# Expert weight loads and row transposes kept apart by semaphores in a fused attention and mixture-of-experts kernel, with four other edits

## The chip, the cores and the metric

One Trainium2 chip, eight cores. Each core computes one batch element of 4096 tokens with 1024 features; nothing passes between the cores. The metric is the device time in microseconds of the slowest core, from the start of its execution to its end. Each core has a matrix engine (PE), a vector engine (DVE), a scalar engine (ACT), a general engine (POOL), a synchronization engine (SP) that here only issues DMAs, and 16 DMA engines that all queues of the core share.

## The reference, cut to what matters

Two layers on `x` of 8 x 4096 x 1024. The first is an additive attention whose two global vectors make each token's work independent of the others; the second is a feed-forward layer with one shared expert and six routed experts, of which each token takes two.

```python
xn = layernorm(x)
q, k, v = xn @ Wq, xn @ Wk, xn @ Wv
gq = sum(q * softmax(q * S), tokens)
p = gq * k
gk = sum(p * softmax(p * S), tokens)
x1 = x + q + (gk * v) @ Wr
t = layernorm(x1)
w, idx = top2(sigmoid(t @ gate_w.T));  w = w / (sum(w) + 1e-8)
y = sum over e of ge[:, e] * ((silu(t @ ew1[e].T) * (t @ ew3[e].T)) @ ew2[e].T)
z = (silu(t @ fc1.T) * (t @ fc2.T)) @ fc3.T
out = x1 + y + z
```

## The kernel before, in words

The program is written out by hand for each engine; every wait is a semaphore written in the source, so the order of the work is the order of the loops on each engine.

**Start and attention.** SP loads the first four input tiles `xr` (128 tokens each), POOL loads the gate weights, then `wq` in four pieces. PE computes q for 32 tiles (L637), then k (L662), then folds Wv, Wr and the global vector into one matrix `wp` (L682, L691).

**Shared part.** For each tile PE computes x1 (L707), ACT normalizes it into a bf16 row tile `ln2` (`norm`), SP stores that tile in DRAM (`row_store`, to `ln_rows`), and PE transposes it back into the big `xT` buffer (L720). The first LEAD = 6 tiles are done ahead (the lead-in); the others are fillers in eight slabs of 512 tokens, in which PE computes the shared expert (L792, L804, L841). In `ln2` there are two buffers in turn, so tile n waits until the store of tile n-2 has landed. POOL meanwhile issues copies of expert weights from f32 to bf16 in DRAM, twelve in all (`copy13` of 4096 KB and `copy2` of 2048 KB per expert, to `ew_bf`), and scatters the routing lists; SP reads the finished list back (`lst`), and DVE needs it.

**Routed part.** The tokens of each expert are gathered in tiles of 128, 69 tile places in all (NTILE), served by three weight streams A, B, C, each with its own weight buffers (`wA`, `wB`, `wC`; in the profile's rows the 1/3 pair and the 2 have one name). `ORDER = [0, 1] * 3 + [0, 1, 2] * 17 + [0, 2] * 6` gives the stream of each tile. For tile n:

- POOL gathers 128 rows by index (`g_rows`, L534, `g<-ln_rows`), five tiles ahead;
- SP turns them by a DMA transpose into `gt` (`g_turn`, L329), four tiles ahead;
- PE does layer 1 (L872, 32 matmuls), ACT and DVE make `hr` from it (L1418, L1240), SP turns it into `ht` (`h_turn`, L338), PE does layer 2 (L886, 16 matmuls) three tiles later, ACT scales it into `yb` (L1411), and POOL adds it to the output rows in DRAM (`y_scatter`, L547);
- POOL loads the weights for the stream's next tile (`load13`, L508, once layer 1 has read them; `load2`, L516, once layer 2 has). Both are indirect loads. Where the next tile belongs to the same expert, all indices lie out of bounds and nothing is moved (below: an empty load); only where the expert changes are rows moved (a real load of 4096 KB or 2048 KB). Which tiles these are depends on the routing.

POOL's order in the loop is g_rows(n+5), load13, load2, y_scatter(n-4); each scatter waits until the one before it has landed. SP's is g_turn(n+4), h_turn(n). No semaphore ties SP's turns to POOL's weight loads.

Of the kernel before, what the change touches and what calls it, by code (L numbers as in the profile page):

```python
# [7 lines left out]
F32 = mybir.dt.float32  # L8
# [28 lines left out]
def build_program():  # L37
# [33 lines left out]
    with es:  # L71
# [32 lines left out]
        wA13, wA2, ht2, yb2, gt2, gt3, g3, gt4, gt5 = overlay([  # L104
            ("wA13", 2 * NC_K * DM, BF16), ("wA2", NC_K * DM, BF16),
            ("ht2", DM, BF16), ("yb2", DM, F32), ("gt2", DM, BF16), ("gt3", DM, BF16),
# [11 lines left out]
        hr0, hr1, hr2, hr3, g0, g1, g2, lst = overlay([  # L118
            ("hr0", DM, BF16), ("hr1", DM, BF16), ("hr2", DM, BF16), ("hr3", DM, BF16),
# [22 lines left out]
                    ("endc", 8, F32), ("selj", LCOL, F32), ("self", 2, F32)]  # L142
        (sW0, sW1, ln20, ln21, hb, s0, s1, ft0, ft1, ft2, ft3, widx, tidx, tw, nti,
# [11 lines left out]
        ln2 = [ln20, ln21]  # L155
# [56 lines left out]
        s_l2 = [sem(f"s_lrow{i}") for i in range(2)]  # L212
        s_w13 = [sem(f"s_wone{i}") for i in range(3)]
# [41 lines left out]
        tile_of = lambda n: FIRST[ORDER[n]] + step_of[n]  # L255
        first_of_stream = [ORDER.index(k) for k in range(3)]
        gt_landed = lambda n: 16 * (len(range(n % 6, n + 1, 6)) - (n % 6 < PE_TURN))

        with nc.Block() as block:

            @block.sync
            def _(y):
                y.dma_start(out=cst[:], in_=cst_in).then_inc(s_cst, 16)
                for i in range(4):
                    y.dma_start(out=xr[i][:], in_=x_in[i*128:(i+1)*128, :]
                                ).then_inc(s_x[i], 16)
# [23 lines left out]
                def row_store(n):  # L290
                    y.wait_ge(s_norm, n + 1)
                    y.dma_start(out=rows_hbm[n*128:(n+1)*128, :], in_=ln2[n % 2][:]
                                ).then_inc(s_l2[n % 2], 16)
# [46 lines left out]

                g_turn(3)
                for n in range(NTILE):
                    if n + 4 < NTILE:
                        g_turn(n + 4)
                    h_turn(n)

            @block.gpsimd
            def _(g):
                g.dma_start(out=gw_v[:, :, 0:8],
                            in_=gwt_in.rearrange("(c p) f -> p c f", p=128)  # L350
                            ).then_inc(s_gw, 16)
# [35 lines left out]
                for k in range(5, 8):  # L387
                    xt_group(k)
                g.memset(zero[:], 0.0).then_inc(s_zero, 1)
# [26 lines left out]
                for j in range(NT):  # L416
# [14 lines left out]
                    if c in (2, 4, 6):  # L431
# [82 lines left out]
                def load2(n):  # L514
# [6 lines left out]

                later = lambda n: next((m for m in range(n + 1, NTILE)
                                        if ORDER[m] == ORDER[n]), None)
# [33 lines left out]
                for p in range(2):  # L557
                    g.wait_ge(s_l2[p], 16 * (NT // 2))
# [30 lines left out]
                for n in range(NTILE - 3, NTILE):  # L589
                    if later(n) is not None:  # L590
                        g.wait_ge(t_ry, n + 1)
                        load2(later(n))
                for n in range(NTILE - 4, NTILE):
                    y_scatter(n)
# [3 lines left out]
            def _(t):  # L598
# [113 lines left out]
                def turn(n):  # L712
# [6 lines left out]
                    for c in range(NC_K):  # L719
                        ins = t.transpose(TB[:, c*128:(c+1)*128],  # L720
                                          ln2[n % 2][:, c*128:(c+1)*128], ident[:])
# [170 lines left out]
                for n in range(NTILE):  # L892
                    layer1(n)
                    if n >= 3:
                        layer2(n - 3)
                layer2(NTILE - 3)
                layer2(NTILE - 2)
                layer2(NTILE - 1)

            @block.vector  # L900
            def _(v):
# [330 lines left out]
                for n in range(NTILE):  # L1232
# [13 lines left out]
            def _(s_):  # L1246
# [81 lines left out]
                def norm(n):  # L1328
                    p = n % 2
                    s_.wait_ge(s_nb2, n + 1)  # L1330
                    if n >= 2:
                        s_.wait_ge(t_tr, n - 1)
                        s_.wait_ge(s_l2[p], 16 * (n // 2))
                    s_.activation(out=ln2[p][:], in_=slot(n)[:], func=AF.Identity,
# [58 lines left out]
                for n in range(PE_TURN):  # L1393
                    s_.wait_ge(t_tg, n + 1)
                    if n == 0:
                        s_.wait_ge(s_l2[0], 16 * (NT // 2))
                        s_.wait_ge(s_l2[1], 16 * (NT // 2))
# [4 lines left out]
                def y_scale(n):  # L1402
# [3 lines left out]
                    else:  # L1406
                        k = (0, 1)[n] if n < 2 else None
                        if k is not None:
# [77 lines left out]
```

## Time and profile before

| | |
|---|---|
| runs | 1873.18, 1660.94, 1740.68 us; median 1740.68 |
| profiled execution | 1645.64 us, span of its slowest core (core 5) 1644.1 us |
| spans of cores 0 to 7 | 1603.6, 1609.1, 1601.6, 1586.3, 1592.8, 1644.1, 1614.5, 1632.4 us |
| busy on core 5 | PE 1485.6 us (90%), DVE 586.7 (36%), ACT 423.3 (26%), POOL 546.8 (33%) |
| chain that ended last | PE 73%, DMA 17%, issue 3%, DVE 3% |
| DMA | 262.60 MB in 230928 packets, 168784 of them under 512 B |

The span runs from a core's first instruction to its last. PE is the busiest engine and its matmuls make most of the chain that ended last; 158.5 us of core 5's span are left in which PE has no matmul. On core 5 the first q matmul begins at 37.1 us, K at 172.8, the lead-in at 339, the slabs at 380, the routed part at 845.6; PE's last matmul ends at 1617.2.

### The profile page before, as it was taken

To read this page: it belongs to the slowest core of one execution; us is meant where nothing else is said; L and a number is where in the kernel's file an instruction comes from. 1 tells how busy PE (TensorE), PEld (TensorE's weight loads), DVE (VectorE), ACT (ScalarE), POOL (GpSimd) and SP (SyncE) were. 2 spreads that over 40 slices of the span, in tenths; PEclk is the share of its full clock that TensorE was granted. 3 is DMA by queue.
4 is the path that set the end of the run, shared out by engine and by line. 5 is a ranking of instruction groups with operands and counts; after the bars stand their busy time and mean duration, and the time that the engine had idled before them with its cause. 6 is when DMAs were issued, how large, how long until landed. Compare 5 with 4: busy or idle time off the path is not lost.

```text
span 1644.1 us, 22319 instructions; the slowest of 8 cores (1586.3 to 1644.1 us)
## 1 busy us (share of the span) xinstructions
PE 1485.6 (90%) x7417; PEld 676.4 (41%) x7417; DVE 586.7 (36%) x1324; ACT 423.3 (26%) x579; POOL 546.8 (33%) x577
## 2 busy tenths in 40 slices
PE   2999899869999999997988999999993999999992
PEld 0443444334444444443333444444441444444441
DVE  1777777543444444443522222222211122222110
ACT  1786355214222222121111222222220121122210
POOL 3114466201030222124222444444341354444422
PEclk9999999999999999998899999999997999999997
DMA  9995959996999855348299777997999998899944
GB/s 193 214 236 136 172 77 106 123 172 109 165 168 176 168 157 132 111 128 110 68 363 262 138 129 128 255 153 175 152 167 132 159 173 135 164 226 222 195 77 64
DMA packets 230928, 262.60 MB, mean 160 GB/s; under 512 B 168784, under 2 KB 169168, under 8 KB 228752
## 3 DMA queue, kind: packets, MB, share of 16 engines
q0 software_dynamic: 68640, 165.58, 58.3%
q1 hardware_dynamic: 162176, 95.59, 25.9%
q8 instruction: 62, 1.02, 0.3%
q14 instruction: 50, 0.41, 0.1%
HBM read 608.09 MB, written 100.14 MB: 431 GB/s over the span
## 4 chain that ended last, share of the span: by engine, by line
PE 73%; DMA 17%; issue 3%; DVE 3%; POOL 1%; another core or an unknown queue 1%; ACT 1%; SPq 0%; DVEq 0%; POOLq 0%; ACTq 0%
PE P L872 22%; PE P L886 11%; DMA out<-yb,tidx 9%; PE P L841 7%; PE P L792 7%; PE P L804 6%; PE P L707 6%; PE P L662 6%; PE P L637 4%; DMA wq_sb<-wq 2%; DMA ht<-hr 1%; DMA wA<-ew_bf,widx 1%; DMA out<-xsC 1%; PE P L691 1%
## 5 line engine op out<-in xcount | busy, mean ns | idle before, releaser
L1240 DVE TENSOR_TENSOR hr<-sR,P 128x1024 bf16<-128x1024 f32 x69 | 84.3, 1221 | 598.3 <-PE P L872 513.3
L1411 ACT ACTIVATE yb<-P,tw 128x1024 f32<-128x1024 f32 x69 | 76.9, 1114 | 445.8 <-PE P L886 337.3
L872 PE MATMUL P<-wC,gt 128*128 128x512 bf16 x736 | 164.1, 381 | 25.5 <-DMA wC<-ew_bf,widx 25.5
L872 PE MATMUL P<-wA,gt 128*128 128x512 bf16 x832 | 183.8, 379 | 2.3 <-DMA wA<-ew_bf,widx 2.3
L547 POOL DMA_INDIRECT out<-yb,tidx x69 | 111.4, 1615 | 167.2 <-DMA out<-yb,tidx 155.4
L872 PE MATMUL P<-wB,gt 128*128 128x512 bf16 x640 | 145.7, 387 | 11.9 <-DVE hr L1240 6.5
L841 PE MATMUL P<-fc,hb 128*128 128x512 bf16 x512 | 117.1, 386 | 14.5 <-DVE hb L1176 11.9
L637 PE MATMUL P<-wq_sb,xT 128*128 128x512 bf16 x512 | 119.5, 389 | 5.1 <-DVE w L946 2.8
L872 PEld LDWEIGHTS P<-wA,gt 128*128 128x128 bf16 x832 | 81.2, 98 | 100.7 <-issue 3.3
L792 PE MATMUL P<-xT,fc 128*128 128x512 bf16 x512 | 120.9, 379 | 1.8 <-ACT xT L1339 1.4
L804 PE MATMUL P<-xT,fc 128*128 128x512 bf16 x512 | 120.9, 379 | 0.0
L462 POOL TENSOR_SCALAR cols<-cols 128x1 f32<-128x1 f32 x32 | 5.9, 185 | 344.7 <-DVE cols L919 335.7
L872 PEld LDWEIGHTS P<-wC,gt 128*128 128x128 bf16 x736 | 72.3, 98 | 113.8 <-issue 28.1
L707 PE MATMUL P<-wp,xT 128*128 128x512 bf16 x512 | 117.5, 384 | 0.9 <-DVE wp L1015 0.9
L662 PE MATMUL P<-wk_sb,xT 128*128 128x512 bf16 x512 | 117.3, 383 | 0.0
L1418 ACT ACTIVATE sR<-P 128x1024 f32<-128x1024 f32 x69 | 70.6, 1024 | 178.5 <-PE P L872 124.7
L872 PEld LDWEIGHTS P<-wB,gt 128*128 128x128 bf16 x640 | 63.4, 99 | 91.1 <-issue 18.5
L886 PE MATMUL P<-wA,ht 128*128 128x512 bf16 x416 | 94.0, 379 | 3.9 <-issue 2.5
L1352 ACT ACTIVATE silu<-P 128x512 f32<-128x512 f32 x64 | 37.7, 591 | 209.2 <-PE P L792 200.7
L886 PE MATMUL P<-wC,ht 128*128 128x512 bf16 x368 | 83.2, 379 | 5.7 <-issue 2.9
L420 POOL TENSOR_TENSOR w<-p,e 128x1024 bf16<-128x1024 f32 x32 | 68.1, 2128 | 55.5 <-ACT e L1310 55.5
L534 POOL DMA_INDIRECT g<-ln_rows,tidx x69 | 68.8, 998 | 50.7 <-DVE tidx L1168 20.9
(175 smaller groups left out, 1736.6 us busy)
## 6 DMA issues: line engine op xcount, KB each, us to landing
ew_bf<-ew POOLq DMA_DIRECT2D x6, 4096.0 KB
xr<-x SPq DMA_DIRECT2D x32, 512.0 KB, 8.8
ew_bf<-ew POOLq DMA_DIRECT2D x6, 2048.0 KB
ln_rows<-ln SPq DMA_DIRECT2D x32, 256.0 KB
xT<-xt POOLq DMA_DIRECT2D x7, 1024.0 KB, 58.8
xsC<-x SPq DMA_DIRECT2D x10, 512.0 KB, 11.4
out<-xsC SPq DMA_DIRECT2D x10, 512.0 KB, 11.8
xsA<-x SPq DMA_DIRECT2D x8, 512.0 KB, 19.4
```

Source lines behind the costliest of these rows:

```text
L547: g.indirect_dma_start(out=out_hbm, out_offset=bass.IndirectOffsetOnAxis(ap=tidx[:, t:t+1], axis=0), in_=y_b[n % 3][:], in_offset=None, co ...
L637: ins = t.matmul(Pm[u % 3][:, h*512:(h+1)*512], xT_v[:, i, c, :], wq_v[:, c, h*512:(h+1)*512], start=(c == 0), stop=(c == NC_K - 1))
L662: ins = t.matmul(Pm[u % 3][:, h*512:(h+1)*512], xT_v[:, j, c, :], wk_v[:, c, h*512:(h+1)*512], start=(c == 0), stop=(c == NC_K - 1))
L707: ins = t.matmul(pb[:, h*512:(h+1)*512], xT_v[:, n, c, :], wp_v[:, c, h*512:(h+1)*512], start=(c == 0), stop=(c == NC_K - 1))
L792: ins = t.matmul(hbank(2 * (j % 2)), fc_v[0][:, c, j*128:(j+1)*128], xT_v[:, 4*s:4*s+4, c, :], start=(c == 0), stop=(c == NC_K - 1))
L804: ins = t.matmul(hbank(2 * (j % 2) + 1), fc_v[1][:, c, j*128:(j+1)*128], xT_v[:, 4*s:4*s+4, c, :], start=(c == 0), stop=(c == NC_K - 1))
L841: ins = t.matmul(hbank(k % 4), hb_v[:, j, tt*128:(tt+1)*128], fc_v[2][:, j, h*512:(h+1)*512], start=(j == 0), stop=(j == NC_K - 1))
L872: ins = t.matmul(Pm[m][:, h*512:(h+1)*512], gt_v[n % 6][:, c, :], w13_v[k][:, m, c, h*512:(h+1)*512], start=(c == 0), stop=(c == NC_K - 1))
L886: ins = t.matmul(Pm[2][:, h*512:(h+1)*512], ht_v[n % 4][:, j, :], w2_v[k][:, j, h*512:(h+1)*512], start=(j == 0), stop=(j == NC_K - 1))
L1240: v.tensor_tensor(out=hr_b[n % 4][:], in0=sR[:], in1=Pm[1][:], op=OP.mult).then_inc(s_hrow, 1)
L1411: s_.activation(out=y_b[n % 3][:], in_=Pm[2][:], func=AF.Copy, scale=tw[:, i:i+1]).then_inc(s_yev, 1)
L1418: s_.activation(out=sR[:], in_=Pm[0][:], func=AF.Silu).then_inc(s_rsilu, 1)
```

## The change

Five edits. Line numbers of the changed kernel are some 20 to 30 higher in the routed part (L329 becomes L350, L338 L359, L508 L538, L516 L546, L534 L561, L547 L574).

1. **Start**: only `xr[0]` goes ahead of `wq`; `xr[1]` to `xr[3]` wait until all of `wq` has landed, and the gate weights are loaded later.
2. **Lead-in**: six separate `ln2` buffers, each with its own semaphore, so that no `norm` of the six waits for a store.
3. **Copies**: two `copy13` beside K (three before), four in slabs 0 to 3; the six `copy2` two by two in slabs 3 to 5, none in slab 6.
4. **Buffers**: `hr0` and `hr1` move to memory that is free earlier; `yb2` takes their place.
5. **Routed part**: the distance from layer 1 to layer 2 is 3 tiles as before, but 2 from tile 62 and 1 from tile 66. POOL issues the scatter first, then the gather, then waits for both turns of SP's last round before it issues loads. SP waits for the landing of those loads before it issues the next two turns.

```diff
+        sWl0, sWl1, _l0, _l1, ln22, ln23, ln24, ln25 = overlay([
...
+        ln2_b = lambda n: [ln20, ln21, ln22, ln23, ln24, ln25][n if n < LEAD else n % 2]
...
+        lag = lambda n: 3 if n < 62 else 2 if n < 66 else 1
+        second = [[m for m in range(max(0, n - 1 - lag(n - 1) + 1), n - lag(n) + 1)]
+                  for n in range(NTILE)]
+        rest = list(range(second[-1][-1] + 1, NTILE))
...
+        loads13 = [[key(later(n))] if later(n) is not None else []
+                   for n in range(NTILE)]
+        loads2 = [[key(later(m)) for m in (second[n - 1] if n else [])
+                   if later(m) is not None] for n in range(NTILE)]
...
-                for i in range(4):
+                y.dma_start(out=xr[0][:], in_=x_in[0:128, :]).then_inc(s_x[0], 16)
+                y.wait_ge(s_wq[3], 16)
+                for i in range(1, 4):
...
+                def weights_landed(n):
+                    for k, st in loads13[n]:
+                        y.wait_ge(s_w13[k], 16 * (st + 1))
+                    for k, st in loads2[n]:
+                        y.wait_ge(s_w2[k], 16 * (st + 1))
+
+                y.wait_ge(s_w2[0], 16)
+                y.wait_ge(s_w2[1], 16)
                 g_turn(3)
+                g_turn(4)
                 for n in range(NTILE):
-                    if n + 4 < NTILE:
-                        g_turn(n + 4)
+                    weights_landed(n)
                     h_turn(n)
+                    if n + 5 < NTILE:
+                        g_turn(n + 5)
...
-                copy13(3)
                 for s in range(NSLAB):
                     for q, f in enumerate(fillers(s)):
                         ln2_scale(f)
-                        if q == 0:
-                            if s < 2:
-                                copy13(4 + s)
-                            else:
-                                copy2(s - 2)
+                        if q == 0 and s < 4:
+                            copy13(2 + s)
+                        if q == 0 and 3 <= s < 6:
+                            copy2(2 * s - 6)
+                        if q == 1 and 3 <= s < 6:
+                            copy2(2 * s - 5)
...
                     if s == NSLAB - 2:
-                        copy2(NE - 1)
...
                 for n in range(NTILE):
+                    for m in second[n - 1] if n else []:
+                        y_scatter(m)
                     if n + 5 < NTILE:
                         g_rows(n + 5)
+                    if n > 0:
+                        g.wait_ge(s_ht[(n - 1) % 4], 16 * ((n - 1) // 4 + 1))
+                    if 3 <= n + 4 < NTILE:
+                        g.wait_ge(s_gt[(n + 4) % 6], gt_landed(n + 4))
+                    g.wait_ge(t_r3, n + 1)
                     if later(n) is not None:
-                        g.wait_ge(t_r3, n + 1)
                         load13(later(n))
                     if n == 1:
                         g.wait_ge(t_h3, 8 * NSLAB)
                         load13(first_of_stream[2])
+                    for m in second[n - 1] if n else []:
+                        if later(m) is not None:
+                            g.wait_ge(t_ry, m + 1)
+                            load2(later(m))
                     if n == 3:
                         g.wait_ge(t_y, 8 * NSLAB)
                         load2(first_of_stream[2])
-                    if n >= 3 and later(n - 3) is not None:
-                        g.wait_ge(t_ry, n - 2)
-                        load2(later(n - 3))
-                    if n >= 4:
-                        y_scatter(n - 4)
...
+                    if s == 0 and j % 2 == 0:
+                        v.wait_ge(t_tr, 3 + j // 2)
+                        v.wait_ge(s_ld[2 + j // 2], 16)
...
-                    elif n == 0:
+                    elif n == 2:
                         v.wait_ge(s_os[7], 16 * slot_ix.count(7))
-                        v.wait_ge(s_os[6], 16 * slot_ix.count(6))
```

POOL's order at the first scatters. In the names, `out<-yb` is y_scatter, `g` the gather, `128x16384` load13, `128x8192` load2; in brackets stand the semaphores that a DMA's issue waits for (`s_gt`, `s_ht`: landing of a turn; `t_r3`, `t_ry`: layer 1 or 2 done on PE; `s_ys`: landing of the scatter before). Before:

```order
L508 DMA wA<-ew_bf,widx 128x16384 [waits t_r3]
L516 DMA wB<-ew_bf,widx 128x8192 [waits t_ry]
L547 DMA out<-yb,tidx 4224x1024 [waits s_yev,s_os0,s_os1,s_os2,s_os3,s_os4,s_os5,s_os6,s_os7,s_os8,s_os9,s_os10,s_os11,s_os12,s_os13]
L534 DMA g<-ln_rows,tidx 128x1024 [waits s_sel,s_gt0]
L508 DMA wB<-ew_bf,widx 128x16384 [waits t_r3]
L516 DMA wA<-ew_bf,widx 128x8192 [waits t_ry]
L547 DMA out<-yb,tidx 4224x1024 [waits s_yev,s_ys]
L534 DMA g<-ln_rows,tidx 128x1024 [waits s_sel,s_gt1]
```

After:

```order
L561 DMA g<-ln_rows,tidx 128x1024 [waits s_sel,s_gt5]
L538 DMA wA<-ew_bf,widx 128x16384 [waits s_ht3,s_gt2,t_r3]
L546 DMA wA<-ew_bf,widx 128x8192 [waits t_ry]
L574 DMA out<-yb,tidx 4224x1024 [waits s_yev,s_ys]
L561 DMA g<-ln_rows,tidx 128x1024 [waits s_sel,s_gt0]
L538 DMA wB<-ew_bf,widx 128x16384 [waits s_ht0,s_gt3,t_r3]
L546 DMA wB<-ew_bf,widx 128x8192 [waits t_ry]
L574 DMA out<-yb,tidx 4224x1024 [waits s_yev,s_ys]
```

The order within a round was gather, load13, load2, scatter. It is now scatter, gather, load13, load2, and load13 waits for the landing of an `ht` and a `gt`.

SP's order at the first turns of the routed part, before (`s_g`, `s_hrow`: the rows to be turned are there):

```order
L329 DMA_TRANSPOSE gt<-g 128x8x128 [waits s_g3,t_h3]
L329 DMA_TRANSPOSE gt<-g 128x8x128 [waits s_g0,t_h3]
L338 DMA_TRANSPOSE ht<-hr 128x8x128 [waits s_hrow,t_y]
L329 DMA_TRANSPOSE gt<-g 128x8x128 [waits s_g1,t_h3]
L338 DMA_TRANSPOSE ht<-hr 128x8x128 [waits s_hrow,t_y]
L329 DMA_TRANSPOSE gt<-g 128x8x128 [waits s_g2,t_r3]
```

After (`s_wone`, `s_wtwo`: landing of load13 and of load2, by stream):

```order
L350 DMA_TRANSPOSE gt<-g 128x8x128 [waits s_wtwo0,s_wtwo1,s_g3,t_h3]
L350 DMA_TRANSPOSE gt<-g 128x8x128 [waits s_g0,t_h3]
L359 DMA_TRANSPOSE ht<-hr 128x8x128 [waits s_wone0,s_hrow,t_y]
L350 DMA_TRANSPOSE gt<-g 128x8x128 [waits s_g1,t_h3]
L359 DMA_TRANSPOSE ht<-hr 128x8x128 [waits s_wone1,s_wone2,s_hrow,t_y]
L350 DMA_TRANSPOSE gt<-g 128x8x128 [waits s_g2,t_r3]
L359 DMA_TRANSPOSE ht<-hr 128x8x128 [waits s_wone0,s_hrow,t_y]
L350 DMA_TRANSPOSE gt<-g 128x8x128 [waits s_g3,t_r3]
L359 DMA_TRANSPOSE ht<-hr 128x8x128 [waits s_wone1,s_wtwo2,s_hrow,t_y]
L350 DMA_TRANSPOSE gt<-g 128x8x128 [waits s_g0,t_r3]
L359 DMA_TRANSPOSE ht<-hr 128x8x128 [waits s_wone0,s_wtwo0,s_hrow,t_ry]
```

Each round's `ht` now stands ahead of its `gt` and waits for the landing of the loads; the first `gt` of all waits for the first load2 of streams A and B.

## Rows read from the trace of the kernel before

**Rows 1.** Spans by core, and the mean granted clock of TensorE.
```profile
core 3: 1586.3 us, clock 0.982
core 5: 1644.1 us, clock 0.970
```

**Rows 2.** Waits of PE on core 5: waited for, us in total, times, longest.
```profile
PE P L604 <- DMA wq_sb<-wq: 27.4, 4, 19.3
PE P L872 <- DMA wC<-ew_bf,widx: 25.5, 1, 25.5
PE TB L720 <- ACT xT L1339: 13.4, 1, 13.4
PE P L841 <- DVE hb L1176: 11.9, 2, 11.0
PE P L872 <- DVE hr L1240: 6.5, 1, 6.5
PE pg L748 <- issue: 4.3, 1, 4.3
```

**Rows 3.** Chain of waits, core 5, up to the routed part: start us, us, what.
```profile
4.83 28.02 DMA wq_sb<-wq
...
352.50 16.86 DMA ln_rows<-ln
...
846.16 21.68 DMA out<-xsC
```

**Rows 4.** Timeline of PE, core 5: start, us, line, operation, count, idle before.
```profile
372.17 5.80 PE L707 MATMUL P<-wp,xT 128*128 128x512 bf16 x16
...
783.90 13.34 PE L841 MATMUL P<-fc,hb 128*128 128x512 bf16 x48 [10.96 <-DVE hb L1176]
```

**Rows 5.** Windows, core 5: length, busy (x instructions) by engine, PEclk, DMA share, GB/s.
```profile
1000.00:1100.00 100.00, 100.00 (x465) 45.36 (x464) 21.04 (x58) 20.27 (x19) 44.87 (x39) 1.00 0.93 191
1200.00:1300.00 100.00, 71.97 (x327) 31.97 (x325) 15.03 (x42) 15.87 (x15) 37.02 (x32) 0.88 1.08 143
```

**Rows 6.** Chain of waits, core 5, around 1240 us.
```profile
1237.04 40.02 DMA out<-yb,tidx
```

**Rows 7.** Timeline of POOL and SP, core 0, one undisturbed round.
```profile
1120.21 1.00 POOL L508 DMA_INDIRECT wC<-ew_bf,widx  x1 [2.71 <-PE P L872]
...
1120.97 1.23 SPq L338 DMA_TRANSPOSE ht<-hr  x1
...
1122.35 1.26 SPq L329 DMA_TRANSPOSE gt<-g  x1
...
1123.66 0.98 POOL L516 DMA_INDIRECT wC<-ew_bf,widx  x1 [2.44 <-PE P L886]
...
1124.95 1.62 POOL L547 DMA_INDIRECT out<-yb,tidx  x1 [0.30 <-issue]
```

**Rows 8.** DMA issues, core 2, 1143.6 to 1144.1 us: count, us to landing.
```profile
gt<-g SPq DMA_TRANSPOSE x1, 3.1
```

**Rows 9.** DMA issues, core 2, 1301.5 to 1302 us: count, us to landing.
```profile
out<-yb,tidx POOLq DMA_INDIRECT x1, 9.6
gt<-g SPq DMA_TRANSPOSE x1, 8.8
```

**Rows 10.** Timeline of POOL and SP, core 2, around the same two issues.
```profile
1300.84 1.62 POOL L547 DMA_INDIRECT out<-yb,tidx  x1 [0.30 <-issue]
...
1301.66 1.23 SPq L329 DMA_TRANSPOSE gt<-g  x1
```

**Rows 11.** Chain of waits, core 5, at one change of expert.
```profile
1504.55 14.28 DMA wA<-ew_bf,widx
```

**Rows 12.** Chain of waits, core 5, its last pieces.
```profile
1625.48 6.02 DMA out<-yb,tidx
...
1632.25 1.55 POOL out L547
```

**Rows 13.** Page, costliest groups: count, busy us, mean ns, idle before.
```profile
L1411 ACT ACTIVATE yb<-P,tw 128x1024 f32<-128x1024 f32 x69 | 76.9, 1114 | 445.8 <-PE P L886 337.3
```

More of the change, by code:

```diff
@@ L212, in build_program @@
         s_l2 = [sem(f"s_lrow{i}") for i in range(2)]
+        s_ld = [sem(f"s_lead{i}") for i in range(LEAD)]
         s_w13 = [sem(f"s_wone{i}") for i in range(3)]
@@ L255, in build_program @@
         tile_of = lambda n: FIRST[ORDER[n]] + step_of[n]
+        lag = lambda n: 3 if n < 62 else 2 if n < 66 else 1
+        second = [[m for m in range(max(0, n - 1 - lag(n - 1) + 1), n - lag(n) + 1)]
+                  for n in range(NTILE)]
+        rest = list(range(second[-1][-1] + 1, NTILE))
         first_of_stream = [ORDER.index(k) for k in range(3)]
+        later = lambda n: next((m for m in range(n + 1, NTILE)
+                                if ORDER[m] == ORDER[n]), None)
+        key = lambda m: (ORDER[m], step_of[m])
+        loads13 = [[key(later(n))] if later(n) is not None else []
+                   for n in range(NTILE)]
+        loads2 = [[key(later(m)) for m in (second[n - 1] if n else [])
+                   if later(m) is not None] for n in range(NTILE)]
+        loads13[1].append((2, 0))
+        loads2[3].append((2, 0))
         gt_landed = lambda n: 16 * (len(range(n % 6, n + 1, 6)) - (n % 6 < PE_TURN))
@@ L388, in _ @@
                     xt_group(k)
+                g.dma_start(out=gw_v[:, :, 0:8],
+                            in_=gwt_in.rearrange("(c p) f -> p c f", p=128)
+                            ).then_inc(s_gw, 16)
                 g.memset(zero[:], 0.0).then_inc(s_zero, 1)
@@ L520, in load2 @@
                         ).then_inc(s_w2[k], 16)
-                later = lambda n: next((m for m in range(n + 1, NTILE)
-                                        if ORDER[m] == ORDER[n]), None)
                 def g_rows(n):
@@ L557, in _ @@
                 for p in range(2):
-                    g.wait_ge(s_l2[p], 16 * (NT // 2))
+                    g.wait_ge(s_l2[p], 16 * ((NT - LEAD) // 2))
+                for n in range(LEAD):
+                    g.wait_ge(s_ld[n], 16)
                 for n in range(3):
@@ L583, in _ @@
                         load2(first_of_stream[2])
-                    if n >= 3 and later(n - 3) is not None:
-                        g.wait_ge(t_ry, n - 2)
-                        load2(later(n - 3))
-                    if n >= 4:
-                        y_scatter(n - 4)
[L589 to L594, printed above, removed]
+                for m in second[-1] + rest:
+                    y_scatter(m)
                 g.wait_ge(s_ys, 16 * NTILE)
@@ L893, in _ @@
                     layer1(n)
[L894 to L898, printed above, removed]
+                    for m in second[n]:
+                        layer2(m)
+                for m in rest:
+                    layer2(m)
             @block.vector
@@ L1330, in norm @@
                     s_.wait_ge(s_nb2, n + 1)
-                    if n >= 2:
+                    if n >= LEAD:
                         s_.wait_ge(t_tr, n - 1)
-                        s_.wait_ge(s_l2[p], 16 * (n // 2))
-                    s_.activation(out=ln2[p][:], in_=slot(n)[:], func=AF.Identity,
+                    if LEAD <= n < LEAD + 2:
+                        s_.wait_ge(s_ld[p], 16)
+                    if n >= LEAD + 2:
+                        s_.wait_ge(s_l2[p], 16 * ((n - LEAD) // 2))
+                    s_.activation(out=ln2_b(n)[:], in_=slot(n)[:], func=AF.Identity,
                                   bias=nb2[p], scale=r2[p]).then_inc(s_norm, 1)
@@ L1406, in y_scale @@
                     else:
-                        k = (0, 1)[n] if n < 2 else None
-                        if k is not None:
-                            s_.wait_ge(s_os[k], 16 * slot_ix.count(k))
+                        k = (0, 1, 6)[n]
+                        s_.wait_ge(s_os[k], 16 * slot_ix.count(k))
                     i = tile_of(n)
@@ L1419, in _ @@
                                   ).then_inc(s_rsilu, 1)
-                    if n >= 3:
-                        y_scale(n - 3)
-                y_scale(NTILE - 3)
-                y_scale(NTILE - 2)
-                y_scale(NTILE - 1)
+                    for m in second[n]:
+                        y_scale(m)
+                for m in rest:
+                    y_scale(m)
     return nc
```

28 lines of the change are left out of this document (14 added, 14 removed).

## The prediction, made before the changed kernel was run

> **What bounds the kernel now.** I read the spans by core first [rows 1]: core 5 ends last, 58 us behind core 3, at nearly the same clock, so the difference is waiting, not arithmetic. Then the waits of PE on core 5 [rows 2]. The reader is to see six stalls that the change aims at: `wq` at the start (27.4 us), the fold of a lead-in tile (13.4), `hb` and the gate product late in the slabs (11.9 and 4.3), the first `hr` (6.5), and a weight load in the routed part (25.5). Beside them PE works without a break: the window 1000 to 1100 holds 465 matmuls and no idle time [rows 5], so a matmul takes 0.215 us and a tile of 48 takes 10.3 us. In 69 tiles that is 712 us, nearly half the kernel. What matters is therefore whether the routed part keeps this pace of 10.3 us a tile once POOL and SP wait for each other in every tile. The chain before it [rows 3] says what released the early stalls, the timelines [rows 7, 10] and landings [rows 8, 9, 11] what a round of DMAs costs.
>
> **Start.** `wq` landed 28.0 us after the chain turned to it [rows 3]. Ahead of its last piece stood four tiles of x and the gate weights; three tiles leave. Gain between 0 (the first tiles' statistics, now late, become the next wait) and 12 us (all of x's and the gate weights' share, under half of the 27.4 us waited for `wq`). I take 8: the x tiles are 1.5 MB in front of 2 MB of `wq`, which goes for a third or more of 28, and a microsecond or two returns as late statistics.
>
> **Lead-in.** PE waited 13.4 us for the `xT` of a lead tile [rows 2], and behind it lay the landing of a row store, 16.86 us [rows 3]. With six buffers that landing is waited for by nobody; the new waits of DVE in slab 0 are for stores issued a slab earlier and cost nothing. After the stall 16 matmuls took 5.80 us instead of 3.44 (0.215 x 16) [rows 4, 5]. Gain 13.4 + 2.4 = 15.8, of which I keep 15.6, since the stores compete with other transfers all the same.
>
> **Copies.** Without a copy in slab 6 the list returns earlier. The stall of 10.96 us, the one of 4.3, and the 13.34 us for 48 matmuls that would take 10.3 [rows 2, 4] add to 18.3; I take 18. Core 3, without these stalls, is 58 us shorter over all [rows 1]. What is late next is nothing I can see: copies beside slabs 3 to 5 are two per slab and PE there reads nothing from DRAM.
>
> PE's first routed tile came at 845.6 us; now it comes at 845.6 - 8 - 15.6 - 18 = **804**.
>
> **hr's buffers.** The first `hr` waited for output stores of 21.68 us [rows 3]; 6.5 us of PE's time hung on it [rows 2]. It goes, but it lies in the stretch that I work out anew below, so it is not a term.
>
> **Jams.** In 1200 to 1300 PE did 327 matmuls in place of 465, at a granted clock of 0.88 [rows 5]: 138 x 0.215 = 30 us lost. A scatter took 40.02 us there [rows 6] where the usual is 6 to 10 [rows 9, 12]. Every such jam in this trace falls on a real load that is in flight beside a turn. The exclusion separates just these, so this loss of some 30 us goes. The Trainium skill, page "DMA: Bandwidth & Descriptors", section "Rules for kernel authors", says that a transpose next to ordinary DMAs needs nothing; if that held for time too, the exclusion would buy none of those 30 us. The 40.02 us [rows 6] speak against reading it so.
>
> **The round, which decides.** After the change one round is a closed loop: turns landed, POOL reacts, load13, load2, these land, SP turns `ht` and `gt`, these land. Its terms:
> - POOL's reaction: the last scatter but one landed at 1625.48 + 6.02 = 1631.50 and the next began at 1632.25 [rows 12]: 0.75.
> - load13 to load2: as load2 to the scatter behind it, 1123.66 to 1124.95 [rows 7]: 1.29.
> - Landing of an empty load2. The trace has no row for it. It can't land before its own issue is over (0.98 [rows 7]), and it moves nothing, so it should land before a clean turn, which moves 256 KB, 3.1 [rows 8]. I take the middle, 2.1. The skill's "DMA: Bandwidth & Descriptors", section "Anatomy of one DMA", gives a fixed part of about 2.0 us for a DMA issued from POOL; by that the round would be 0.1 shorter.
> - SP's reaction 0.1, from the `ht` turn to the `gt` turn 1122.35 - 1120.97 = 1.38 [rows 7], landing of that one, clean, 3.1 [rows 8].
>
> Sum 0.75 + 1.29 + 2.1 + 0.1 + 1.4 + 3.1 = 8.75 us, below PE's 10.3. But POOL's scatter now stands right behind load2, so it is issued 1.29 after it, 0.9 ahead of the `ht` turn (1.29 + 2.1 + 0.1 - 2.58 with the load13 at 0). How a turn fares there is seen once: the scatter of 1300.84 and the turn of 1301.66, 0.82 later, landed after 9.6 and 8.8 us, both at 1310.4 [rows 9, 10], not after 6.0 [rows 12] and 3.1 [rows 8]. The turn's small packets share the DMA engines with the scatter's. With two turns behind it I take 9.8 from the scatter's issue. The round is then 2.58 + 9.8 + 0.75 = **13.1 us**, above 10.3. Its ends by the bounds of the empty load: 12.1 and 14.1. Nothing lets it out of this state: POOL waits for no PE result (`yb` and `hr` are there long before), so it issues the scatter at once in every round. A round in which PE is the slower one would have the scatter late or early, away from the turns; but the loop starts far behind, see next.
>
> **Start of the routed part.** SP's first turn now waits for load2 of streams A and B. The DMA backlog there cleared at 846.16 + 21.68 = 867.84, 22.2 after PE's first tile [rows 3]. From PE's first tile on: 22.2; two turns 4.5; round 0 without load2 7.5; round 1 with the real load13 of stream C, 0.75 + 1.29 + 14.3 [rows 11] + 0.1 + 1.4 + 3.1 = 20.9; round 2 7.5; round 3 with a real load2. Its price I take by bytes: half of what a load13 has over an empty one, (14.3 - 2.1) / 2 = 6.1, so 8.75 + 6.1 + 4.3 for the scatter behind it = 19.2. Together **82 us** for four tiles that PE would do in 41. PE stands 41 us behind before the steady part begins.
>
> **Steady part.** Rounds 4 to 68 are 65 x 13.1 = 851.5. In this trace core 5 has five more changes of expert after that; each now stands in the loop with 12.2 for load13 and 6.1 for load2: 5 x 18.3 = 91.5. The last five rounds have no `gt` turn: -10.
>
> **Tail.** Layer 2 3.4, `yb` 1.1 [rows 13], reaction 0.75, and from the last scatter's issue to the end 1644.1 - 1632.25 = 11.85 [rows 1, 12]: 17. The shorter distance between the layers at the end saves some 12 us of drain only where PE is the bound; here PE has already caught up and waits for `ht`.
>
> **Sum.** 804 + 82 + 851.5 + 91.5 - 10 + 17 = 1836 for the span, and 1.5 for what lies around it (1645.6 - 1644.1): **1838 us**, 192 more than the profiled execution. That execution is 5.5% below the median of the runs shown (1740.68) and 1% below the lowest (1660.94), so I hold 1838 against some 1646 to 1660. It will be alike on all cores, since the loop and not their clock sets the pace; they should end within some 20 us of each other.
>
> **Rivals.**
> - *B, PE stays the bound: faster.* If a scatter beside the turns costs them little, the round is 8.75 and the point from which it decides is 10.3. For it: `gt` alone next to nothing lands in 3.1 [rows 8], and a round of the loop has 1.6 us to spare. Then PE loses the 41 us of the start, does 69 tiles in 712, loses at each change of expert what three tiles of distance don't cover (some 4 us x 5), and the tail 17: 804 + 41 + 712 + 20 + 17 + 1.5 = 1596. Against it: [rows 9]. Place: the wait of PE on `ht` would be absent from the windows after 950.
> - *C, mixed: the round settles between.* If rounds alternate, or the scatter costs the turns 1 to 3 us and not 4.3, the round is 10.5 to 12.1: 804 + 82 + 65 x 11.3 + 91.5 - 10 + 17 + 1.5 = 1720, from 1668 to 1775. For it: [rows 9] is one pairing; the turn's delay depends on how far behind the scatter it comes.
> - *D, the exclusion does not do what it says.* Gathers and scatters stay beside the turns. If jams as in [rows 6] came from them, five or more of some 15 us each stand in the closed loop: 1838 + 75 = 1913.
>
> **Chances.** Forecast A 0.56, B 0.26, C 0.14, D 0.04. A's own range is 1775 to 1900: 65 x 1.0 to either side from the bounds of the empty load, and the start's 0 to 12. For 8 in 10 the range takes in C and the upper half of B, 1610 to 1900. A measurement of this kernel tells 2% from no change. Faster by over 2% (below some 1613) are three quarters of B, 0.20; within 2% the rest of B and the low end of C, 0.09; slower 0.71.
>
> **What would show it.** In the profile of the changed kernel: PE's first q matmul near 29 us, no 13 us wait at the transposes of the lead-in, no wait for `hb` in slab 6, PE's first routed tile near 804. In a window of 100 us around 1100 some 48 x 100 / 13.1 = 366 matmuls in place of 465, PE waiting for `ht` in every tile, POOL idle until a turn lands; scatters landing after 9 us and turns after 7 to 9, at a distance of 13.1 us from `gt` to `gt`; no landing over 20 us. Wrong it would be if the turns land in 3 us beside a scatter: then a window shows 465 matmuls, and the time is B's. It would also be wrong upwards if PE, idle a fifth of each round, is granted a lower clock: at 0.88 [rows 5] a tile takes 11.7 us and is still hidden in 13.1; at half of full speed it would take 20.6 and set the pace.

## The result, and the profile after

The changed kernel takes 1889.69 us (median of 10 runs, 1876.12 to 1954.45). The kernel before, ten runs with those shown above, takes 1684.11 (1631.11 to 1873.18). The ratio is 1.146, with a 95% interval from 1.135 to 1.157; it is not the ratio of the two medians (1.122), since runs in which one die was disturbed are left out of this ratio and of all ratios below. The forecast was 1838: the right side, 2.7% under the time, and too small a change (below).

The traces shown are of a second profiled execution of the changed kernel (E9 below, 1884.89 us). From its page:

```profile
span 1883.3 us, 22598 instructions; the slowest of 8 cores (1834.7 to 1883.3 us)
PE 1562.2 (83%) x7417; PEld 688.9 (37%) x7417; DVE 587.3 (31%) x1324; ACT 424.0 (23%) x579; POOL 547.8 (29%) x577
...
PE 38%; DMA 36%; issue 12%; SPq 5%; DVE 3%; POOL 3%; another core or an unknown queue 2%; ACT 1%; POOLq 0%; DVEq 0%; ACTq 0%
DMA gt<-g 18%; PE P L871 6%; PE P L737 5%; PE P L692 5%; PE P L822 5%; PE P L834 5%; DMA wA<-ew_bf,widx 5%; DMA wC<-ew_bf,widx 4%; DMA wB<-ew_bf,widx 4%; PE P L667 3%; SPq L359 3%; PE P L902 2%; PE P L916 2%; PE P L721 1%
```

The chain that ended last was 73% PE before; now DMA has as much of it as PE, and its largest piece is the landing of `gt` (18%). "issue" and SP's own issue add another sixth. That is the signature of a loop of small waits, not of one long one.

Waits of PE, core 0 (waited for, us in total, times, longest):

```profile
PE P L916 <- DMA wA<-ew_bf,widx: 81.2, 14, 14.9
PE P L916 <- DMA wC<-ew_bf,widx: 56.7, 13, 11.3
PE P L916 <- DMA wB<-ew_bf,widx: 43.5, 13, 10.8
...
PE P L737 <- DVE xsC L1054: 15.1, 1, 15.1
```

These answer [rows 2]. The one long wait for weights (25.5) is gone, and forty short ones, 181 us together, stand in its place. Layer 2 (L916) waits for its load2, not for `ht` as the prediction has it: the empty load stands in the loop ahead of the turns.

Chain of waits, core 0, one round of the loop (start us, us, what):

```profile
1010.05 7.14 DMA gt<-g
...
1018.00 0.64 POOL wA L538
...
1019.30 2.10 DMA wC<-ew_bf,widx
1021.57 1.24 SPq L359
...
1022.96 7.24 DMA gt<-g
```

From `gt` to `gt` 12.91 us: landing 7.14, POOL's reaction 0.8, load13 to load2 1.30, landing of an empty load 2.10, SP's reaction and the `ht` turn's issue 1.6. PE is not in it. The scatter beside these turns, from the timeline of POOL and SP:

```profile
1007.70 1.63 POOL L574 DMA_INDIRECT out<-yb,tidx  x1 [0.31 <-issue]
1008.67 1.24 SPq L359 DMA_TRANSPOSE ht<-hr  x1
...
1010.05 4.51 SPq L350 DMA_TRANSPOSE gt<-g  x1
```

And the landings on core 0 from 1000 to 1100 us (count, median us):

```profile
out<-yb,tidx POOLq DMA_INDIRECT x8, 7.0
ht<-hr SPq DMA_TRANSPOSE x7, 7.1
...
gt<-g SPq DMA_TRANSPOSE x7, 7.2
wC<-ew_bf,widx POOLq DMA_INDIRECT x6, 2.1
```

A turn lands in 7.2, against 3.1 with nothing beside it [rows 8]. The Trainium skill, page "DMA: Bandwidth & Descriptors", section "Anatomy of one DMA", gives a fixed part of about 2.0 us for a DMA that POOL issues. The trace agrees: 2.10 us for an empty load.

### The profile page after: what moved, and what is told of

Same layout as the page of the kernel before. It is cut to its first block, busy times and chain, and to the rows that moved or that the text cites. A ratio compares the mean times of both kernels' runs of the same rounds, so it can differ in the third digit from the quotient of the medians.

```text
span 1915.3 us, 22598 instructions; the slowest of 8 cores (1830.8 to 1915.3 us)
## 1 busy us (share of the span) xinstructions
PE 1588.7 (83%) x7417; PEld 695.6 (36%) x7417; DVE 587.2 (31%) x1324; ACT 424.4 (22%) x579; POOL 548.6 (29%) x577
## 4 chain that ended last, share of the span: by engine, by line
PE 40%; DMA 37%; issue 11%; SPq 4%; DVE 3%; POOL 2%; another core or an unknown queue 2%; ACT 1%; POOLq 0%; DVEq 0%; ACTq 0%
DMA gt<-g 18%; PE P L871 6%; PE P L692 5%; DMA wA<-ew_bf,widx 5%; PE P L737 5%; PE P L902 5%; PE P L822 5%; DMA wB<-ew_bf,widx 4%; PE P L834 4%; DMA wC<-ew_bf,widx 4%; PE P L916 4%; SPq L359 3%; PE P L667 3%; DMA xsW<-x 2%
## 5 line engine op out<-in xcount | busy, mean ns | idle before, releaser
L902 PE MATMUL P<-wA,gt 128*128 128x512 bf16 x832 | 198.0, 400 | 32.5 <-DMA wA<-ew_bf,widx 32.5
L916 PE MATMUL P<-wA,ht 128*128 128x512 bf16 x416 | 116.0, 442 | 76.8 <-DMA wA<-ew_bf,widx 75.4
L902 PE MATMUL P<-wC,gt 128*128 128x512 bf16 x736 | 170.6, 392 | 7.8 <-DMA wC<-ew_bf,widx 7.8
L871 PE MATMUL P<-fc,hb 128*128 128x512 bf16 x512 | 133.0, 417 | 22.4 <-issue 19.3
L916 PE MATMUL P<-wC,ht 128*128 128x512 bf16 x368 | 102.1, 440 | 57.0 <-DMA wC<-ew_bf,widx 53.9
L574 POOL DMA_INDIRECT out<-yb,tidx x69 | 112.7, 1634 | 71.8 <-ACT yb L1444 50.1
L822 PE MATMUL P<-xT,fc 128*128 128x512 bf16 x512 | 124.1, 386 | 6.0 <-issue 3.2
L737 PE MATMUL P<-wp,xT 128*128 128x512 bf16 x512 | 117.9, 385 | 10.7 <-DVE xsC L1054 9.7
L834 PE MATMUL P<-xT,fc 128*128 128x512 bf16 x512 | 124.2, 385 | 3.0 <-issue 3.0
L916 PE MATMUL P<-wB,ht 128*128 128x512 bf16 x320 | 84.5, 424 | 42.9 <-DMA wB<-ew_bf,widx 42.8
L538 POOL DMA_INDIRECT wA<-ew_bf,widx x26 | 26.1, 1004 | 251.1 <-DMA gt<-g 184.6
L916 PEld LDWEIGHTS P<-wA,ht 128*128 128x128 bf16 x416 | 44.6, 110 | 146.4 <-issue 119.8
```

What stands on the lines that cost most here:

```text
L574: g.indirect_dma_start(out=out_hbm, out_offset=bass.IndirectOffsetOnAxis(ap=tidx[:, t:t+1], axis=0), in_=y_b[n % 3][:], in_offset=None, co ...
L737: ins = t.matmul(pb[:, h*512:(h+1)*512], xT_v[:, n, c, :], wp_v[:, c, h*512:(h+1)*512], start=(c == 0), stop=(c == NC_K - 1))
L822: ins = t.matmul(hbank(2 * (j % 2)), fc_v[0][:, c, j*128:(j+1)*128], xT_v[:, 4*s:4*s+4, c, :], start=(c == 0), stop=(c == NC_K - 1))
L834: ins = t.matmul(hbank(2 * (j % 2) + 1), fc_v[1][:, c, j*128:(j+1)*128], xT_v[:, 4*s:4*s+4, c, :], start=(c == 0), stop=(c == NC_K - 1))
L871: ins = t.matmul(hbank(k % 4), hb_v[:, j, tt*128:(tt+1)*128], fc_v[2][:, j, h*512:(h+1)*512], start=(j == 0), stop=(j == NC_K - 1))
L902: ins = t.matmul(Pm[m][:, h*512:(h+1)*512], gt_v[n % 6][:, c, :], w13_v[k][:, m, c, h*512:(h+1)*512], start=(c == 0), stop=(c == NC_K - 1))
```

## The experiments

All kernels are built from the changed one or the one before by the edit shown. Ratios are to the kernel before, run beside them. Below, a jam is a load that moves rows and takes over 20 us from its issue to its last packet.

**E1, no exclusion.** Everything else of the change stays.

```diff
-                y.wait_ge(s_w2[0], 16)
-                y.wait_ge(s_w2[1], 16)
...
-                    weights_landed(n)
...
-                    if n > 0:
-                        g.wait_ge(s_ht[(n - 1) % 4], 16 * ((n - 1) // 4 + 1))
-                    if 3 <= n + 4 < NTILE:
-                        g.wait_ge(s_gt[(n + 4) % 6], gt_landed(n + 4))
```

> The changed kernel with every wait between weight loads and turns taken out (SP's on the loads, POOL's on the turns); the order scatter, gather, loads and the four other edits stay. Theory L (closed loop): the routed part falls back to PE's 10.3 us a tile, one core's routed part takes 740 to 770 us in place of some 1000, and the kernel 1610 to 1660 us; jams of 20 to 40 us beside real loads come back. Rival O (the new order or the other four edits cost the time): it stays above 1800.

Measured: 1666.96 us, against 1653.19 for the kernel before beside it; no interval for the ratio. The routed part is back at PE's pace between changes of expert (core 3, window 1000 to 1100), and a jam is back (waits of PE on core 3):

```profile
1000.00:1100.00 100.00, 100.00 (x465) 45.38 (x464) 21.43 (x60) 20.36 (x19) 44.38 (x39) 1.00 0.91 169
```

```profile
PE P L909 <- DMA wB<-ew_bf,widx: 35.6, 3, 34.6
PE P L864 <- DVE hb L1201: 15.6, 2, 14.7
```

Theory L holds in its mechanism, O falls. The total is some 7 us above the upper end of its span, and the routed part took 782 to 812 us on the eight cores, not 740 to 770 (before 762 to 799; what of this the new order costs and what the jams, no run separates). Without the exclusion, the four other edits with the new order have brought no gain that these runs show.

**E2, exclusion alone.** The kernel before, with POOL's and SP's loops of the changed one, and a distance of three tiles throughout.

```diff
+        lag = lambda n: 3
...
+                    weights_landed(n)
                     h_turn(n)
+                    if n + 5 < NTILE:
+                        g_turn(n + 5)
```

> The kernel before with only the exclusion and the order scatter, gather, loads; the start, the lead-in, the copies, the buffers and the distance of three tiles are as before. Theory L: rounds of some 12.6 us as in the changed kernel, so the whole loss of 230 to 280 us is there, and the time is 1880 to 1930. Rival O: below 1750.

Measured: 1872.21 us, ratio 1.147 (1.130 to 1.163). That is the ratio of the whole change, 1.146, and the middle rounds of its cores are 12.6 to 13.3 us. The loss is in the exclusion with its order. The time lies 8 us under the expected span of 1880 to 1930.

**E3, SP waits for the loads, POOL not for the turns.** The POOL lines of E1's diff go, SP's stay.

> The changed kernel with one half of the exclusion: SP still waits until the loads of the round have landed before it turns, POOL no longer waits for the turns before it issues loads. The loop is open. Theory L: PE sets the pace again, 10.3 us a tile, 1600 to 1660 us, and since no turn starts beside a real load there are few jams, so it is at or a little below the kernel without any exclusion. Rival H (each half costs by itself, because a turn that waits for the load lands beside the scatter): rounds of 11 to 12.5 us, 1700 to 1850.

Measured: 1661.66 us, ratio 1.017 (0.989 to 1.045). Core 3 from 1100 to 1200 us:

```profile
1100.00:1200.00 100.00, 100.00 (x465) 45.33 (x464) 21.42 (x60) 20.10 (x20) 47.08 (x40) 1.00 0.97 163
```

The loop is open and PE sets the pace, but jams are not fewer, as theory L had it; see E6.

**E4, POOL waits for the turns, SP not for the loads.** SP's lines of E1's diff go, POOL's stay.

> The changed kernel with the other half: POOL waits for the landing of the last round's turns before it issues loads, SP turns as soon as the rows are there. Theory L: the loop is open here too; POOL's chain of a round is scatter 1.6, gather 1.0, loads 2.3 us and the wait for a turn, under 10.3, so 1600 to 1680 us, with jams, since a turn can start inside a real load. Rival H: 1700 to 1850.

Measured: 1673.22 us, ratio 1.028 (1.005 to 1.052). Waits of PE on core 5 show the jams; the real loads of 1209.14 and 1409.32 us were issued within 0.5 us of an `ht` turn, one just after it and one just before:

```profile
PE P L913 <- DMA wA<-ew_bf,widx: 47.3, 5, 26.5
PE P L913 <- DMA wB<-ew_bf,widx: 23.0, 2, 20.1
```

Either half costs little; only both together close the loop.

**E5, full exclusion without the scatter's transfer.** POOL writes a small tile of its own in its place, so the routed experts' part is missing from the output.

```diff
...
-                    g.indirect_dma_start(
-                        out=out_hbm, out_offset=bass.IndirectOffsetOnAxis(
-                            ap=tidx[:, t:t+1], axis=0),
-                        in_=y_b[n % 3][:], in_offset=None, compute_op=OP.add
-                        ).then_inc(s_ys, 16)
+                    g.memset(nosc[:], 0.0).then_inc(s_ys, 1)
...
```

> The changed kernel with its full exclusion, but the scatter replaced by a small write of POOL into memory of its own, so the routed experts' results are never added to the output. Theory S (the scatter beside the turns makes the round 12.6 us and not 8.8): turns land in 3.1 to 3.5 us, the loop is below PE's 10.3, undisturbed rounds take 10.3 us with PE without idle time, 1640 to 1700 us. Rival W (the waits of the loop are enough by themselves, whatever stands beside them): rounds of 12 us or more, above 1800.

Measured: 1673.26 and 1680.98 us in the two of four runs that the ratio rests on, ratio 1.012 (1.001 to 1.022). Core 0, windows 1000 to 1100 and 1100 to 1200:

```profile
1000.00:1100.00 100.00, 100.00 (x465) 45.32 (x464) 19.95 (x59) 21.36 (x20) 28.07 (x36) 1.00 0.50 111
1100.00:1200.00 100.00, 97.28 (x451) 43.78 (x449) 20.89 (x57) 19.22 (x18) 27.56 (x36) 1.00 0.51 135
```

465 matmuls again, with every semaphore of the exclusion in place. The rival "the waits are enough by themselves" falls for the rounds with empty loads: the handshake fits into 10.3 us as long as no scatter stands in or beside it. The turns land in 3.8 and 4.3 us here, beside the gather. The exclusion is not free even so. From the first routed tile to the end the cores take a median of 825 us (818 to 840), against 799 in E1 and 1016 in E9: of the 217 us that the exclusion costs there, some 190 go with the scatter, and some 26 stay (one trace each). The start and the changes of expert still stand in the loop, which is the likely place of these; no run separates them.

**E10, the scatter away from the turns.** POOL waits for the turns first, then issues scatter, gather, loads.

```diff
                 for n in range(NTILE):
+                    if n > 0:
+                        g.wait_ge(s_ht[(n - 1) % 4], 16 * ((n - 1) // 4 + 1))
+                    if 3 <= n + 4 < NTILE:
+                        g.wait_ge(s_gt[(n + 4) % 6], gt_landed(n + 4))
                     for m in second[n - 1] if n else []:
                         y_scatter(m)
                     if n + 5 < NTILE:
                         g_rows(n + 5)
-                    if n > 0:
-                        g.wait_ge(s_ht[(n - 1) % 4], 16 * ((n - 1) // 4 + 1))
-                    if 3 <= n + 4 < NTILE:
-                        g.wait_ge(s_gt[(n + 4) % 6], gt_landed(n + 4))
```

> The changed kernel with full exclusion, but the scatter and the gather come right after the turns have landed and ahead of the loads, so they are no longer issued after the loads and beside the turns. Theory S: turns land in 3.1 to 3.6 us, but the scatter's 1.9 and the gather's 1.3 us of issue and their landing now stand in the loop, and the loads land behind them: 0.75 + 7.1 + 1.4 + 3.2 = 12.4 us a round, so the time stays within 25 us of the changed kernel's. Rival F (only the scatter beside the turns made the loop slow): rounds of 10.4 us and 1650 to 1700 us.

Measured: 1936.78 us, ratio 1.184 (1.168 to 1.200). Landings on core 0, 1000 to 1100 us:

```profile
ht<-hr SPq DMA_TRANSPOSE x8, 3.3
gt<-g SPq DMA_TRANSPOSE x8, 3.1
out<-yb,tidx POOLq DMA_INDIRECT x7, 6.4
...
wC<-ew_bf,widx POOLq DMA_INDIRECT x5, 4.0
```

The turns are clean at 3.1 to 3.3, exactly as on [rows 8], so, with E5, the scatter beside them is what had made them 7. Yet the round is 13.6 to 13.8 us (middle of 68 on each core), since the scatter's 1.6 and the gather's 1.0 us of issue stand in the loop now and the loads land behind them (3.4 to 4.0 in place of 2.1). The 12.4 was too low: from the scatter's issue to the landing of load2 it took 7.8 and 8.7 us in two rounds of core 0 (1006.17 to 1013.99, 1019.42 to 1028.16), where 7.1 was expected. Rival F falls. The time is 52 us above the one run of the changed kernel beside it, twice the 25 expected.

**E6, as E3 with the copies at their old places.**

```diff
-                    if c in (2, 4):
+                    if c in (2, 4, 6):
...
+                copy13(3)
...
-                        if q == 0 and s < 4:
-                            copy13(2 + s)
-                        if q == 0 and 3 <= s < 6:
-                            copy2(2 * s - 6)
-                        if q == 1 and 3 <= s < 6:
-                            copy2(2 * s - 5)
+                        if q == 0:
+                            if s < 2:
+                                copy13(4 + s)
+                            else:
+                                copy2(s - 2)
...
+                        copy2(NE - 1)
...
```

> SP waits for the loads, POOL does not wait for turns, and the copies of expert weights are at their places of the kernel before (three beside K, one before the slabs, one per slab after that, one in slab 6). Theory C (two copies in a slab hold back the output stores and through them the x tile that PE's x1 needs): no wait for x1 of 8 to 21 us in slab 5, PE's first routed tile at 800 to 825 us in place of 820 to 867, the kernel 1620 to 1645. Rival (the stall goes back to the list at 765 to 826 and the first routed tile does not come earlier): 1650 to 1670.

Measured: 1663.35 us, ratio 1.005 (0.999 to 1.011). Waits of PE on core 3:

```profile
PE P L913 <- DMA wA<-ew_bf,widx: 38.9, 4, 26.1
PE P L831 <- DVE hb L1205: 16.9, 1, 16.9
```

The wait for x1 in slab 5 is gone and the wait for the list is back, of the same size; the first routed tile comes at 821 to 842. Theory C has the mechanism and not the gain: the rival is right. This trace also shows how a jam comes about in spite of SP's half of the exclusion. Timeline of POOL and SP on core 3, then the chain:

```profile
1196.17 4.07 SPq L350 DMA_TRANSPOSE gt<-g  x1
...
1196.85 1.00 POOL L539 DMA_INDIRECT wB<-ew_bf,widx  x1 [0.61 <-issue]
...
1198.11 1.10 POOL L547 DMA_INDIRECT wA<-ew_bf,widx  x1 [0.27 <-issue]
```

```profile
1198.11 44.51 DMA wA<-ew_bf,widx
```

The load of 1196.85 is an empty one (no packet of its rows is in the trace). The one of 1198.11, a load2, moves rows; POOL issued it 1.9 us after the turn, and it landed 44.51 us later. The turn itself landed after 45.2, at 1241.4, and the next scatter, issued at 1201.67, after 43.3. SP's half makes a turn wait for the loads of its own round; nothing makes POOL's next load wait for that turn. The order of the two does not decide it: in E1 and E8 real loads jammed too that were issued 0.8 us ahead of a turn.

**E7, as E6 with a distance of three tiles to the end**, and **E8, E7 without any exclusion.**

```diff
-        lag = lambda n: 3 if n < 62 else 2 if n < 66 else 1
+        lag = lambda n: 3
```

> As the one before, with the distance of three tiles to the end. Theory C: the waits of layer 2 for weights near the end (4 to 12 us, three of them) go, and four scatters in a row after the last matmul come back, so within 8 us of the one before, either way; 1615 to 1650.

> No exclusion at all, old copies, distance three: what is left of the change is the start, the lead-in, the buffers and POOL's order. Theory J (SP's wait alone avoids jams and costs nothing): this is 10 to 30 us slower than the one before, with a jam of 20 us or more on some core. Rival: within 5 us of it.

Measured: E7 1657.81 us, ratio 0.997 (0.991 to 1.004), level with the kernel before and the lowest of all variants; it is within 8 us of E6, but above the expected 1615 to 1650. E8 1690.53, no interval; 33 us above E7 by the medians of five and ten runs. Its core 3 shows jams:

```profile
PE P L914 <- DMA ht<-hr: 30.8, 1, 30.8
PE P L914 <- DMA wB<-ew_bf,widx: 24.8, 1, 24.8
```

The traces do not bear theory J out, though. Counted in the DMA packets of all eight cores, from 60 us after the first routed tile on:

| kernel | waits of the exclusion | real loads | jams | longest, us |
|---|---|---|---|---|
| before | none | 76 | 4 | 42.1 |
| E1 | none | 77 | 5 | 53.5 |
| E8 | none | 77 | 3 | 43.8 |
| E4 | POOL's | 76 | 5 | 45.0 |
| E3 | SP's | 77 | 5 | 33.2 |
| E6 | SP's | 77 | 7 | 48.4 |
| E7 | SP's | 76 | 8 | 56.2 |
| changed, E9, E2, E5, E10 | both | 419 | 0 | 17.2 |

With one half there are no fewer jams than without any; only with both are they gone. What sets E7 and E8 apart is open.

**E9, the changed kernel again.**

> The changed kernel itself once more, for a trace with both dies alike. Theory L: undisturbed rounds of 12.6 us on every core, PE's first routed tile at 820 to 850, cores ending between 1825 and 1885; the spread comes from that first tile and from rounds that were disturbed. Rival K (the clock decides the spread): the cores' rounds differ in their middle value by over 0.5 us and go with the clock.

Measured: 1884.89 us. The spans of its two ends, and of core 0:

```profile
core 0: 1858.1 us, clock 0.922
...
core 3: 1834.7 us, clock 0.934
...
core 7: 1883.3 us, clock 0.922
```

The middle of a core's rounds is 12.68 to 13.05 us, and does not follow the clock (0.922 on cores 0 and 7, with 13.05 and 12.95; 0.934 on core 3, with 12.68). Rival K falls. The cores' first routed tiles lie at 824 to 825 (cores 0, 1 and 3), 830, 842, 843, 864 and 877 (core 7), and that decides the last end, though not the whole order: core 7 ends last, 52 us behind core 3 at its first routed tile, with a routed part 3 us shorter. Theory L had the first routed tile at 820 to 850; two cores lie above it.

## Why the prediction was right or wrong, point by point

The last two columns are from the timelines of E9, us.

| step | forecast | core 0 | core 7, the slowest |
|---|---|---|---|
| first routed tile on PE | 804 | 824.3 | 877.2 |
| first routed tile to round 4's `ht` turn | 82 + 3.5 | 94.0 | 86.0 |
| a round, middle of 68 | 13.1 | 13.05 | 12.95 |
| first routed tile to the end | 1032 | 1033.8 | 1006.1 |
| span | 1836 | 1858.1 | 1883.3 |

**The round: mechanism and size right.** Empty load 2.1 as taken, reaction 0.8 for 0.75, and from the scatter's issue to the landing of the last turn 9.5 (1007.70 to 1017.19) for 9.8; E5 and E10 show that the scatter is the deciding term. E2 shows that the whole loss is here. Two details were wrong. PE waits for load2, not for `ht`. And a turn behind a scatter was not "seen once" before: on cores 0 to 3 the trace before has 23 `gt` turns issued 0.5 to 1.0 us after a scatter, which landed after a median of 7.2 us, and 21 turns issued under 0.5 us after one, with a median of 3.3. The one pair that the prediction took, 8.8, is on the high side of the first group; the second group would have been the case for rival B. That one pair out of many led to 9.8 where 9.5 was measured is in part luck. PE's clock did fall, as allowed for: 0.97 and 0.88 in the windows of core 0 from 1000 and from 1100 us. PE's two routed lines have 4% of the chain that ended last, so it did not set the pace.

**Changes of expert: too dear.** At core 0's tile 18 a real load made the round 24.0 us, and the next, whose turns now came long after the scatter, 10.4: 8.3 more than two rounds of 13.05, not 12.2. The sum had left out that a late turn escapes the scatter: on all cores a load13 cost 6 to 12 us more than its two rounds, 8.7 on average, and a load2 some 5, not 6.1. By an estimate from these, five changes are worth 68 us, not 91.5. The routed part of seven of eight cores came 8 to 34 us shorter than 1032.

**Jams: gone, as forecast.** No load of the changed kernel made PE wait over 14.9 us on core 0 or 16.6 on core 7; before there was a landing of 40.02 [rows 6], and with half an exclusion one of 44.51 (E6). Of the 419 real loads counted with both waits none jammed. But a jam is rare without them too: before, each of the 76 real loads counted had a turn issued beside it, and 4 jammed. The Trainium skill, page "DMA: Bandwidth & Descriptors", section "Rules for kernel authors", says that a transpose next to ordinary DMAs needs nothing. Read as a rule on time, the traces agree for most such pairs (72 of 76 before) and not for the jams. As advice it fits this kernel: without the two waits it takes 1666.96 us (E1), with them 1889.69.

**The first routed tile: the step that failed.** I had 804; it was 824 to 877. The three terms:
- *Start, forecast 8, measured 4.* On core 0 the first x1 comes at 336.3 us, before at 340.1. The chain of E9's core 0 shows `wq` landing at 20.7 us, 12 us earlier than on core 5 before, and the next tile of x, landing at 33, taking its place as the wait. The prediction had given that late tile a microsecond or two back; it took 8:

```profile
4.01 16.68 DMA wq_sb<-wq
...
21.14 11.81 DMA xr<-x
```

- *Lead-in, forecast 15.6, measured 14.1.* From the first x1 to slab 0 it took 26.0 us on core 0 (336.3 to 362.3), before 40.1 (340.1 to 380.2). Right.
- *Copies, forecast 18, measured 0 and worse.* From slab 0 to the first routed tile core 0 takes 462.0 us, before 461.1. The prediction said that PE reads nothing from DRAM beside slabs 3 to 5 and that nothing was late next. The kernel's x1 needs a tile of x, though, and that load waits for an output store that shares the DMA engines with two copies. Chain of core 0:

```profile
704.12 20.91 DMA out<-xsC
...
725.09 17.05 DMA xsC<-x
```

The stall of 15.1 us at L737 took the place of the one at `hb` (14.2 on core 0 before). E6 turns the copies back and gets the old stall back with nearly the same total (460.9 us on its core 0). Beside that, cores 6 and 7 took 61 to 65 us for a slab in place of 58 in slabs 1 to 4, with PE's matmuls of L871 waiting 19.6 us for "issue" on core 7 and a granted clock of 0.94 in its windows there:

```profile
PE P L871 <- issue: 19.6, 17, 2.2
```

```profile
530.00:588.00 58.00, 53.74 (x277) 24.52 (x275) 24.63 (x55) 11.02 (x15) 9.20 (x17) 0.94 0.82 144
```

Such slabs are also in traces of E2, with the old copies, and not on every core; their cause is open.

**The size of the change: too small.** Two things. The span was forecast for one core, and the kernel's time is that of the slowest of eight: 20 us of spread were forecast, 49 measured (1834.7 to 1883.3); between those two ends, the first routed tile makes 52 and the routed part -3. And the forecast of 1838 was 192 us above the profiled execution, 1.12 times its 1645.6; but against the median then shown, 1740.68, it is a change of 5.6% only, where 14.6% was measured. The profiled execution was near what the kernel takes beside the experiments (medians 1653 to 1660), the median shown was not. Set against the profiled execution, as the prediction itself does, the forecast change is 192 / 1646 = 11.7%, four fifths of the measured one; the rest, some 52 us of time, is the first routed tile, late by 20 us on core 0 and by 73 on core 7, less what the routed part fell short of 1032 (26 us on core 7).

**The rivals.** B (the scatter costs the turns little) fell by the landings of 7.2. Its time of 1596 also was too low: E5, where the round is fast, took 1673.26 and 1680.98; there, too, each tile of the start and each change of expert stands in the loop. C fell with the round at 12.7 to 13.0. D fell: with gathers and scatters still beside the turns, no real load of the changed kernel jammed.

## What to carry to other kernels

Two semaphore waits in opposite directions between two engines that issue DMAs make a closed loop; add up one turn of it, landings included, and compare it with the busiest engine's time for the same work before anything else. In such a sum take each landing as it is beside what will be in flight then: 3.1 or 7.2 us of the same transfer decided some 210 us here (E5 against the changed kernel). A protection against a rare event of 20 to 40 us must cost less in each of 69 rounds than the event divided by them, well under 1 us; and when a stall is moved by shifting transfers, look for the next load that shares the DMA engines with them.

## What the runs showed of the hardware

- A turn beside a load that moves rows is mostly harmless and now and then jams: before, 4 of 76 such loads took 22.7 to 42.1 us, E1, E3, E4, E6, E7 and E8 have 33 in 460, up to 56.2, and a turn in flight then waits too (45.2 in E6). With no turn beside them a load13 took a median of 13.8 us and a load2 of 8.8 (92 real loads of E9, longest 16.2).
- A turn behind a scatter issued 1 us before lands in 7.1, and the scatter in 7.0; apart they take 3.1 to 3.3 and 6.4 (medians of core 0, 1000 to 1100 us, E9 and E10). Issued under 0.5 us behind a scatter, turns landed after 3.3 (median of 21 turns, cores 0 to 3, before).
- An indirect load whose indices all lie out of bounds still takes 2.1 us to land, and 3.4 to 4.0 behind a scatter and a gather of the same queue (E10).
